# A mixture-of-experts stage: the always-on experts ahead of the routed ones, and the routing spread over their steps

## The chip, the cores and the metric

The kernel runs on one core of one Trainium2 chip. Its engines are PE (TensorE; its weight loads are shown as PEld), DVE (VectorE), ACT (ScalarE), POOL (GpSimd) and SP (SyncE, which issues transfers). The metric is the device time of one execution in microseconds (us), as the median of several runs; lower is better.

## The reference, cut to what matters

The kernel is a chain of eight stages (two cross-attentions, a state-space scan, two expert layers and others) over 2048 rows of 128 features, all in float32. The change touches the last stage only:

```python
logits = xt @ gate_w.T                                  # 2048 x 15
scores = softmax(logits)
topk_w, topk_idx = top_k(scores, 3)
topk_w = topk_w / (sum(topk_w) + 1e-20)
comb = zeros((T, 15)).at[arange(T)[:, None], topk_idx].add(topk_w)
h = einsum('td,efd->etf', xt, fc1_w) + fc1_b[:, None, :]
xh, g = h[..., :128], h[..., 128:]
a = gelu(g) * xh * geglu_mult[:, None, :]
yexp = einsum('etf,edf->etd', a, fc2_w) + fc2_b[:, None, :]
y = einsum('etd,te->td', yexp, comb)
# the shared expert, the same form with an inner width of 256, weight 1 for every row
return y + ys                                           # xt is layernorm(x), and x is added to the result
```

Every expert is computed for every row, and the weight `comb` is zero where an expert was not chosen. The shared expert of width 256 is stored as two experts of width 128, so there are NE = 17 experts, numbers 15 and 16 being the shared ones.

## The kernel before

The last stage is `shared_experts_stage`. The 2048 rows lie as 16 tiles of 128 rows (NT = 16), rows on partitions; four tiles form a chunk c of 512 columns. The stage is two blocks of code with a barrier of all engines between them (L1761 and L1866 are the lines of the blocks' ends).

First block. DVE gathers the row statistics (L160), ACT takes the root (L1775), DVE normalises the 16 tiles into `k.rs` (L1819), PE turns them into PSUM (L1791) and ACT copies them into `xT` (L1778), which holds all rows with features on partitions. PE makes the logits of all tiles (L1797). DVE then works out the routing: maximum and difference (L1827, L1828), after ACT's Exp (L1780) the softmax (L1830 to L1833), the three highest of each row (`top_experts`: MAX8 at L1023, MATCH_REPLACE8 at L1027, L1029, L1030), and their share (L1835 to L1838), which gives `comb`. PE turns the weights to have experts on partitions (L1801), ACT copies them (L1783), PE multiplies them with the 16 output biases `b2` (L1808), and DVE adds the product to the residual (L1844), which starts the accumulator `acc`.

Second block. SP loads the weights of the first two experts (L1871) and later one more after every expert (L1876). POOL makes the product of each expert's down weights with its multiplier (`w2`, L1895). There are 68 steps, one for each expert and chunk. In a step PE projects the next step's chunk up (`project_up`, L1922, two matmuls of 512 columns, which the trace shows as four), then this step's gated chunk down (L1936, four matmuls of 128 columns, shown as eight). ACT takes the Gelu of one half (L1910), DVE multiplies it with the other (`gate`, L1948, which runs one step ahead) and adds the step's result, weighted by `comb`, to the accumulator (L1959, four instructions). The buffers `up`, `dn`, `gl` and `a` are double. The engines' 17 experts are a first one, a counted loop (`Fori`) over pairs, and two last ones. At the end SP waits for the last step's sum and stores the result in four transfers of 256 KB (L1884).

The helper `reused(engine, semaphore, count)` is a wait that is left out where the count is zero or below. `Order` is a counter by which DVE waits for its own earlier instruction. The stage ahead of this one, `memory_stage`, is written out without a loop on all engines.

Of the kernel before, what the change touches and what calls it, by code (L numbers as in the profile page):

```python
# [13 lines left out]
ALU = mybir.AluOpType  # L14
# [5 lines left out]
P = 128  # L20
# [1715 lines left out]
def shared_experts_stage(nc, k):  # L1736

    NA = E1 + 1
    sem = lambda name: k.sem(f"s_{name}")
    with ExitStack() as ctx:  # L1740
# [6 lines left out]
        with ExitStack() as inner:  # L1747
            def isb(name, shape):
                return inner.enter_context(nc.sbuf_tensor(f"s_{name}", shape, F32))

            lg, score, picked = isb("logits", [P, NT, E1]), isb("scores", [P, NT, E1 + 5]), isb("picked", [P, NT, E1 + 5])
            values, red, b2, combT = isb("values", [P, NT, 8]), isb("reduced", [P, 3, NT]), isb("b2", [NA, P]), isb("weightsT", [NA, NT, P])
            std, rstd = isb("std", [P, NT]), isb("rstd", [P, NT])
            varied, std_made, norm_steps, xn_ready = (sem(n) for n in ("varied", "std_made", "norm_steps", "xn_ready"))
            turned = inner.enter_context(nc.psum_tensor("s_turned_p", [P, 4, 512], F32))
            lp = inner.enter_context(nc.psum_tensor("s_logit_p", [P, 512], F32))
            filled, steps, turned_s, xT_ready, logit_done, shifted, exp_ready, b2_loaded = (
                sem(n) for n in ("filled", "router_steps", "rows_turned", "xT_ready", "logit_done", "shifted", "exp_ready", "b2_loaded"))
            comb_ready, combT_done, combT_ready, bias_done, acc_ready = (
                sem(n) for n in ("comb_ready", "combT_done", "combT_ready", "bias_done", "acc_ready"))  # L1760
            with nc.Block() as block:  # L1761
                @block.sync
                def _(sp):
                    sp.dma_start(b2[:, :], k.dram["b2"]).then_inc(b2_loaded, 16)

                @block.gpsimd
                def _(pool):
                    pool.memset(score[:, :, :], -1.0).then_inc(filled, 1)
                    pool.memset(comb[:, :, :], 1.0).then_inc(filled, 1)

                @block.scalar
                def _(act):
                    act.preload_act_table_set("sqrt_and_others")
                    act.wait_ge(varied, 1)
                    act.activation(std[:, :], variances(k), ACT.Sqrt, bias=k.eps[:, :]).then_inc(std_made, 1)  # L1775
                    for c in range(4):
                        act.wait_ge(turned_s, c + 1)
                        act.activation(xT[:, c * 512:(c + 1) * 512], turned[:, c, :], ACT.Copy).then_inc(xT_ready, 1)  # L1778
                    act.wait_ge(shifted, 1)
                    act.activation(lg[:, :, :], lg[:, :, :], ACT.Exp).then_inc(exp_ready, 1)  # L1780
                    for c in range(4):
                        act.wait_ge(combT_done, c + 1)
                        act.activation(combT[:, 4 * c:4 * c + 4, :], turned[0:NA, c, :].rearrange("p (t n) -> p t n", n=P),  # L1783
                                       ACT.Copy).then_inc(combT_ready, 1)

                @block.tensor
                def _(pe):
                    for t in range(NT):
                        if t % 4 == 0:
                            pe.wait_ge(xn_ready, t // 4 + 1)  # L1790
                        mm = pe.transpose(turned[:, t // 4, t % 4 * P:(t % 4 + 1) * P], k.rs[:, t * P:(t + 1) * P], k.c["ident"])  # L1791
                        if t % 4 == 3:
                            mm.then_inc(turned_s, 1)
                    for t in range(NT):
                        if t % 4 == 0:
                            pe.wait_ge(xT_ready, t // 4 + 1)
                        mm = pe.matmul(lp[:, t * E1:(t + 1) * E1], xT[:, t * P:(t + 1) * P], k.c["gate"], start=True, stop=True)  # L1797
                    mm.then_inc(logit_done, 1)
                    pe.wait_ge(comb_ready, 1)
                    for t in range(NT):  # L1800
                        mm = pe.matmul(turned[0:NA, t // 4, t % 4 * P:(t % 4 + 1) * P], comb[:, t, 0:NA], k.c["ident"], start=True, stop=True)  # L1801
                        if t % 4 == 3:
                            mm.then_inc(combT_done, 1)
                    pe.wait_ge(b2_loaded, 16)
                    for t in range(NT):
                        if t % 4 == 0:
                            pe.wait_ge(combT_ready, t // 4 + 1)
                        mm = pe.matmul(turned[:, t // 4, t % 4 * P:(t % 4 + 1) * P], combT[:, t, :], b2[:, :], start=True, stop=True)  # L1808
                        if t % 4 == 3:
                            mm.then_inc(bias_done, 1)  # L1810
# [311 lines left out]
```

## Time and profile before

| | |
|---|---|
| median of three runs | 1596.8 us (1592.28 to 1598.43) |
| the profiled execution's own time | 1587.97 us |
| its span, first to last instruction | 1585.9 us |
| PE busy | 1255.7 us, 79% |
| DVE busy | 1025.6 us, 65% |
| ACT busy | 745.4 us, 47% |
| POOL busy | 437.5 us, 28% |
| mean granted clock of PE | 0.907 of full speed |
| the last stage in the span | 1363 to 1585.9 us |

All positions are in microseconds from the start of the span, in the one profiled execution. The busy shares are averages over eight stages with different limits, so they say little about one of them; the rows below are of the last stage, but where a group says otherwise. A granted clock of 0.50 is 1.2 GHz, one of 1.00 is 2.4 GHz.

### The profile page before, as it was taken

Reading aid. Unit: us, or ns where it says so; the run is one execution under the profiler, and the core shown is the slowest. Engines: PE = TensorE matmul, PEld = TensorE weight load, DVE = VectorE, ACT = ScalarE, POOL = GpSimd, SP = SyncE. Lnnn points to the kernel's source line nnn. Section 1 sums busy time; section 2 is a strip of 40 time slices with the busy share of each in tenths; the row PEclk is TensorE's granted clock in tenths of the full one; section 3 lists DMA queues with packets and bytes.
Section 4 is the critical chain, followed back from the end, with each engine's and each line's share of the span. In section 5 each row is a group of like instructions: output and inputs, shape, how many; then the busy total and the mean of one; then the engine's idle time right before and its main releaser. Section 6 shows DMA issues by size and latency. Waiting matters only on the chain. (4 is left out here: it accounts for less than half of the span.)

```text
span 1585.9 us, 43991 instructions
## 1 busy us (share of the span) xinstructions
PE 1255.7 (79%) x18120; PEld 945.5 (60%) x18120; DVE 1025.6 (65%) x2300; ACT 745.4 (47%) x1432; POOL 437.5 (28%) x372
## 2 busy tenths in 40 slices
PE   2999667664775599789975489999999986399997
PEld 2898522222554477667764377777777776256664
DVE  1999678996786699757645345554454552656665
ACT  1666577762455477556634343434343432322221
POOL 2565346671000466434401112121212120100000
PEclk9999878997998699979988799999999996599999
DMA  6000000000000000000000100000000000000001
GB/s 223 16 18 12 1 11 0 1 0 1 1 0 0 21 18 18 2 2 2 2 1 20 35 3 4 3 4 3 3 3 4 3 4 2 1 21 20 19 16 37
DMA packets 21298, 21.99 MB, mean 14 GB/s; under 512 B 2768, under 2 KB 19840, under 8 KB 20608
## 3 DMA queue, kind: packets, MB, share of 16 engines
q1 hardware_dynamic: 20832, 19.37, 4.2%
q8 instruction: 136, 2.23, 0.6%
q14 instruction: 42, 0.34, 0.1%
q10 hardware_dynamic: 288, 0.05, 0.0%
HBM read 16.72 MB, written 2.10 MB: 12 GB/s over the span
## 5 line engine op out<-in xcount | busy, mean ns | idle before, releaser
L1706 DVE TENSOR_TENSOR m_masked<-m_lower,all_pack_cst 128x1024 f32<-128x1024 f32 x64 | 78.4, 1225 | 101.0 <-PE m_lower L1520 100.1
L1922 PE MATMUL s_up<-s_xT,s_expert_weights 128*128 128x512 f32 x272 | 130.4, 603 | 3.5 <-DMA s_expert_weights<-in_experts_dram 3.5
L973 PE MATMUL b_y_bank<-b_states_c,all_pack_cst 128*128 128x512 f32 x128 | 77.6, 706 | 44.7 <-DVE b_states_c L927 43.3
L1636 POOL TENSOR_TENSOR m_q_factors<-all_pack_cst,m_c 128x512 f32<-128x512 f32 x16 | 16.8, 1048 | 343.6 <-DVE m_c L1683 343.6
L1910 ACT ACTIVATE s_gates<-s_up,s_expert_weights 128x512 f32<-128x512 f32 x68 | 46.7, 687 | 133.6 <-PE s_up L1922 133.6
L1616 ACT ACTIVATE m_inverse_T<-m_change 128x512 f32<-128x512 f32 x64 | 38.1, 596 | 118.7 <-PE m_change L1508 118.7
L733 POOL TENSOR_TENSOR b_inverse_u<-b_inverse,b_sqrt_delta_x 128x512 f32<-128x512 f32 x64 | 79.6, 1273 | 48.6 <-ACT b_inverse L802 47.5
L1948 DVE SCALAR_TENSOR_TENSOR s_gated<-s_up,s_expert_weights,s_gates 128x512 f32<-128x512 f32 x68 | 51.1, 751 | 63.4 <-ACT s_gates L1910 50.4
L1936 PEld LDWEIGHTS s_down<-s_down_weights,s_gated 128*128 128x128 f32 x544 | 71.3, 191 | 32.9 <-issue 32.0
L1457 PE MATMUL m_front<-m_hT,all_pack_w_e 128*128 128x128 f32 x512 | 82.1, 303 | 3.6 <-DVE m_q_products L1694 1.5
L1520 PE MATMUL m_lower<-m_inverse,m_k_products 32*128 32x64 f32 x2048 | 73.1, 278 | 11.8 <-ACT m_outT L1623 6.3
L919 DVE TENSOR_TENSOR_SCAN b_states<-b_a_bar,b_b_bank 128x512 f32<-128x512 f32 x64 | 77.8, 1215 | 0.5
L1520 PEld LDWEIGHTS m_lower<-m_inverse,m_k_products 32*128 32x128 f32 x2048 | 64.5, 188 | 19.6 <-issue 9.4
L1959 DVE SCALAR_TENSOR_TENSOR all_x_tiles<-s_down,s_weights,all_x_tiles 128x128 f32<-128x128 f32 x272 | 76.0, 343 | 0.2 <-PE s_down L1936 0.2
L387 POOL TENSOR_TENSOR a_probs<-a_probs,a_row_recip 128x1024 f32<-128x1024 f32 x32 | 60.6, 1896 | 54.7 <-DVE a_row_recip L496 54.6
L387 POOL TENSOR_TENSOR dc_probs<-dc_probs,dc_row_recip 128x1024 f32<-128x1024 f32 x32 | 60.0, 1896 | 50.1 <-DVE dc_row_recip L496 50.1
L1457 PEld LDWEIGHTS m_front<-m_hT,all_pack_w_e 128*128 128x128 f32 x512 | 67.5, 203 | 8.3 <-issue 3.8
L1936 PE MATMUL s_down<-s_down_weights,s_gated 128*128 128x128 f32 x544 | 71.8, 275 | 0.7 <-DVE s_gated L1948 0.7
L224 POOL TENSOR_TENSOR all_x_tiles<-all_x_tiles,all_sum_tiles 128x512 f32<-128x512 f32 x8 | 11.6, 1452 | 219.4 <-DVE all_sum_tiles L195 219.4
L1922 PEld LDWEIGHTS s_up<-s_xT,s_expert_weights 128*128 128x128 f32 x272 | 47.5, 195 | 38.2 <-issue 34.5
L973 PEld LDWEIGHTS b_y_bank<-b_states_c,all_pack_cst 128*128 128x128 f32 x128 | 25.0, 219 | 75.6 <-DVE b_states_c L927 61.6
L1596 ACT ACTIVATE m_exp<-m_front 128x512 f32<-128x512 f32 x64 | 38.6, 602 | 65.5 <-PE m_front L1457 65.5
(415 smaller groups left out, 3346.6 us busy)
## 6 DMA issues: line engine op xcount, KB each, us to landing
s_expert_weights<-in_experts_dram SPq DMA_DIRECT2D x17, 193.5 KB, 2.4
all_pack_w_e<-in_w_e_dram SPq DMA_DIRECT2D x1, 2056.0 KB, 18.7
a_context<-in_ctxT_dram SPq DMA_DIRECT2D x16, 128.0 KB, 2.3
dc_context<-in_ctxT_dram SPq DMA_DIRECT2D x16, 128.0 KB, 2.3
all_pack_w_d<-in_w_d_dram SPq DMA_DIRECT2D x1, 1408.0 KB, 15.6
all_rows<-in_rows_dram SPq DMA_DIRECT2D x1, 1088.0 KB, 8.6
all_pack_w_c<-in_w_c_dram SPq DMA_DIRECT2D x1, 1026.0 KB, 12.0
turned_rows<-all_x_tiles SPq DMA_DIRECT2D x4, 256.0 KB, 2.3
```

What stands on the lines that cost most here:

```text
L387: pool.tensor_tensor(pr[:, j, b, :, :], pr[:, j, b, :, :], rd[:, b, :].unsqueeze(2).to_broadcast([P, NPAIR, NK]), ALU.mult).then_inc(p_rea ...
L733: pool.tensor_tensor(w[:, s % SLOTS, :], inv[:, s % SLOTS, :], u[:, chunk(c)], ALU.mult).then_inc(w_ready, 1)
L919: dve.tensor_tensor_scan(h[:, s % 4, :], ab[:, s % SLOTS, :], bb[:, s % BANKS, :], 0.0, ALU.mult, ALU.add).then_inc(h_ready, 1)
L973: pe.matmul(yp[:, s // NSTATE % 2, :], k.c["ident"], hc[:, s % 4, :], start=False, stop=s % NSTATE == NSTATE - 1).then_inc(added, 1)
L1457: mm = pe.matmul(F[:, g % 2, a * P:(a + 1) * P], w[:, n * P:(n + 1) * P], hT[:, :], start=True, stop=True)
L1520: mm = pe.matmul(Yp[:, q, 64 * g:64 * g + 64].rearrange("p (b w) -> p b w", w=2 ** l), flat(gk[quad(q), j, 4 * g:4 * g + 4, :]), even_bloc ...
L1706: dve.tensor_tensor(Ym[:, :, :, :], Yp[:, :, 0:256].rearrange("p q (g n) -> p q g n", n=64), k.c[f"lvl{l}"].unsqueeze(1).unsqueeze(1).to_b ...
L1910: act.activation(gl[:, c % 2, :], up[:, c % 2, 1, :], ACT.Gelu, bias=w[j]["b1"][:, 1:2]).then_inc(g_ready, 1)
L1922: mm = pe.matmul(up[:, c % 2, h, :], w[j]["fc1"][:, h * F1:(h + 1) * F1], xT[:, c * 512:(c + 1) * 512], start=True, stop=True)
L1936: mm = pe.matmul(dn[:, c % 2, q * P:(q + 1) * P], a[:, c % 2, q * P:(q + 1) * P], w2[:, j, :], start=True, stop=True)
L1948: dve.scalar_tensor_tensor(a[:, c % 2, :], up[:, c % 2, 0, :], w[j]["b1"][:, 0:1], gl[:, c % 2, :], ALU.add, ALU.mult).then_inc(a_ready, 1)
L1959: ins = dve.scalar_tensor_tensor(acc[:, r], dn[:, c % 2, q * P:(q + 1) * P], flat[:, bass.ds(t * NE + e, 1)], acc[:, r], ALU.mult, ALU.add)
```

## The change

The two blocks become one. The order of the experts is 15, 16, 0 to 14 (`TURN`). The first two experts' weights are loaded at the start of the stage, ahead of `b2`. After the logits PE begins with the projections at once; the routing is cut into six pieces, which DVE runs in the steps 0 to 5, between `gate` of the next step and `mix` of this one. The shared experts' results need no weight, so their `mix` is one addition of 512 columns; the first one adds to the residual. The turning of the weights is done by chunk at the ends of the steps 8, 10, 12 and 14, the product with the biases at the ends of the steps 9, 11, 13 and 15, and DVE adds it to the accumulator in the steps 10, 12, 14 and 16. ACT copies the turned weights in the steps 9, 11, 13 and 15. The table of Exp is loaded ahead of the four copies, the one of Gelu right behind Exp. All loops are written out. The result is stored by chunk as soon as the last expert's sum of the chunk is there, in 16 transfers of 64 KB, half of them issued by SP and half by ACT. PSUM: `turned` now lies in the four banks of `up`, and the logits and turned weights share `lp`; the biases have `bp`.

The diff, cut to its core. Left out are declarations of tiles and semaphores, the turning and the logits on PE, the first part of ACT, POOL, and the bodies of `project_up`, `gate` and the six pieces, which hold the instructions of before.

```diff
     NA = E1 + 1
+    TURN = list(range(E1, NE)) + list(range(E1))
+    NSH = NE - E1
+    N = 4 * NE
+    BIAS = 4 * NSH
...
-        with ExitStack() as inner:
...
-            turned = inner.enter_context(nc.psum_tensor("s_turned_p", [P, 4, 512], F32))
-            lp = inner.enter_context(nc.psum_tensor("s_logit_p", [P, 512], F32))
...
+        up = ctx.enter_context(nc.psum_tensor("s_up", [P, 2, 2, 512], F32))
+        dn = ctx.enter_context(nc.psum_tensor("s_down", [P, 2, 512], F32))
+        lp = ctx.enter_context(nc.psum_tensor("s_logit_p", [P, 512], F32))
+        bp = ctx.enter_context(nc.psum_tensor("s_bias_p", [P, 512], F32))
+        turned = [up[:, c // 2, c % 2, :] for c in range(4)]
+        def store(eng, c, q):
+            eng.wait_ge(mixed, N - 4 + c + 1)
+            eng.dma_start(k.out.rearrange("t (g q) d -> q t g d", q=4)[q][:, 4 * c:4 * c + 4, :],
+                          acc[32 * q:32 * q + 32, chunk(c)].rearrange("p (g d) -> p g d", d=P)).then_inc(out_stored, 16)
+        with nc.Block() as block:
+            @block.sync
+            def _(sp):
+                for p in range(2):
+                    sp.dma_start(ew[:, p, :], k.dram["experts"][TURN[p]]).then_inc(e_loaded[p], 16)
+                sp.dma_start(b2[:, :], k.dram["b2"]).then_inc(b2_loaded, 16)
+                for p in range(2, NE):
+                    sp.wait_ge(dn_done, 4 * (p - 2) + 4)
+                    sp.wait_ge(a_ready, 4 * (p - 2) + 4)
+                    sp.dma_start(ew[:, p % 2, :], k.dram["experts"][TURN[p]]).then_inc(e_loaded[p % 2], 16)
+                for c in range(4):
+                    for q in (0, 1):
+                        store(sp, c, q)
...
+            @block.scalar
...
+                for n in range(N):
...
+                    act.activation(gl[:, c % 2, :], up[:, c % 2, 1, :], ACT.Gelu, bias=w[p % 2]["b1"][:, 1:2]).then_inc(g_ready, 1)
+                    if n - BIAS - 1 in (0, 2, 4, 6):
+                        b = (n - BIAS - 1) // 2
+                        act.wait_ge(combT_done, b + 1)
+                        act.activation(combT[:, 4 * b:4 * b + 4, :], lp[0:NA, :].rearrange("p (t n) -> p t n", n=P), ACT.Copy).then_inc(combT_ready, 1)
+                for c in range(4):
+                    for q in (2, 3):
+                        store(act, c, q)
+            @block.tensor
+                def weights_turned(c):
                     pe.wait_ge(comb_ready, 1)
+                    for t in range(4):
+                        mm = pe.matmul(lp[0:NA, column(t)], comb[:, 4 * c + t, 0:NA], k.c["ident"], start=True, stop=True)
+                    mm.then_inc(combT_done, 1)
+                def bias(c):
...
+                    pe.wait_ge(combT_ready, c + 1)
+                    reused(pe, bias_added, c)
+                    for t in range(4):
+                        mm = pe.matmul(bp[:, column(t)], combT[:, 4 * c + t, :], b2[:, :], start=True, stop=True)
+                    mm.then_inc(bias_done, 1)
+                project_up(0)
+                for n in range(N):
+                    if n < N - 1:
+                        project_up(n + 1)
+                    pe.wait_ge(a_ready, n + 1)
+                    pe.wait_ge(w2_ready, p + 1)
+                    reused(pe, mixed, n - 1)
+                    for q in range(4):
+                        mm = pe.matmul(dn[:, c % 2, column(q)], a[:, c % 2, column(q)], w2[:, p % 2, :], start=True, stop=True)
+                    mm.then_inc(dn_done, 1)
+                    if n - BIAS in (0, 2, 4, 6):
+                        weights_turned((n - BIAS) // 2)
+                    if n - BIAS - 1 in (0, 2, 4, 6):
+                        bias((n - BIAS - 1) // 2)
...
+                routing = [softmax, highest, lambda: mark(0), lambda: mark(8), keep, share]
+                def mix(n):
...
+                    dve.wait_ge(dn_done, n + 1)
+                    if p < NSH:
+                        dve.tensor_tensor(acc[:, chunk(c)], dn[:, c % 2, :], acc[:, chunk(c)] if p else k.xe[:, chunk(c)], ALU.add).then_inc(mixed, 1)
+                        return
...
+                    ins.then_inc(mixed, 1)
+                lower()
+                gate(0)
+                for n in range(N):
+                    if n < N - 1:
+                        gate(n + 1)
+                    if n < len(routing):
+                        routing[n]()
...
+                    mix(n)
+                    if n - BIAS - 2 in (0, 2, 4, 6):
+                        dve.wait_ge(mixed, n + 1)
+                        add_bias((n - BIAS - 2) // 2)
```

## Rows read from the trace of the kernel before

**Rows 1.** The loop's whole stretch: busy time and count by engine, then granted clock.

```profile
1395.80:1577.00 181.20, 180.50 (x816) 113.54 (x816) 120.33 (x336) 46.72 (x68) 6.78 (x17) 0.99 0.06 17
```

**Rows 2.** Chain that ended last: start, duration, what; its first pieces here and its last.

```profile
1393.32 2.42 DMA s_expert_weights<-in_experts_dram
...
1395.79 6.20 PE s_up L1922 x8
...
1575.81 1.17 PE s_down L1936 x8
```

**Rows 3.** Timeline, turning, logits, routing: start, duration, engine, line, operation, idle before and releaser.

```profile
1366.17 4.15 PE L1791 MATMUL s_turned_p<-all_pack_cst,all_sum_tiles 128*128 128x128 f32 x16 [21.00 <-DVE all_sum_tiles L1819]
...
1370.15 3.74 PE L1797 MATMUL s_logit_p<-all_pack_w_f,s_xT 128*128 128x15 f32 x32
...
1375.25 0.40 DVE L1830 TENSOR_REDUCE s_reduced<-s_logits 128x16 f32<-128x240 f32 x1 [0.47 <-ACT s_logits L1780]
...
1376.41 1.39 DVE L1023 MAX8 s_values<-s_scores 128x8 f32<-128x20 f32 x16
...
1378.05 0.09 DVE L1027 MATCH_VALUE_LOAD s_picked<-s_values,s_scores 128x8 f32 x1
...
1382.24 0.41 DVE L1838 TENSOR_TENSOR s_weights<-s_logits,s_reduced 128x240 f32<-128x240 f32 x1
```

**Rows 4.** Timeline, turning of the weights, bias product and its additions.

```profile
1382.70 5.85 PE L1801 MATMUL s_turned_p<-all_pack_cst,s_weights 128*16 128x128 f32 x32 [8.81 <-DVE s_weights L1838]
...
1387.72 0.59 ACT L1783 ACTIVATE s_weightsT<-s_turned_p 16x512 f32<-16x512 f32 x1 [0.80 <-PE s_turned_p L1801]
...
1388.59 0.59 ACT L1783 ACTIVATE s_weightsT<-s_turned_p 16x512 f32<-16x512 f32 x1 [0.29 <-PE s_turned_p L1801]
...
1391.46 0.69 DVE L1844 TENSOR_TENSOR all_x_tiles<-s_turned_p,all_residual_tiles 128x512 f32<-128x512 f32 x1 [0.20 <-PE s_turned_p L1808]
...
1392.35 0.69 DVE L1844 TENSOR_TENSOR all_x_tiles<-s_turned_p,all_residual_tiles 128x512 f32<-128x512 f32 x1 [0.20 <-PE s_turned_p L1808]
```

**Rows 5.** Busy time by window: logits, first steps; PEclk behind the engines.

```profile
1370.00:1372.00 2.00, 2.00 (x20) 2.00 (x18) 0.00 (x0) 1.63 (x2) 0.00 (x0) 0.97 0.00 0
...
1372.00:1374.00 2.00, 1.89 (x17) 1.79 (x16) 0.07 (x1) 0.25 (x1) 0.00 (x0) 0.89 0.00 0
...
1400.00:1401.00 1.00, 1.00 (x3) 0.37 (x2) 0.68 (x1) 0.29 (x1) 0.00 (x0) 0.57 0.00 0
```

**Rows 6.** Timeline, one step of the loop: gate, mix, and the next step's weight load.

```profile
1405.36 0.75 DVE L1948 SCALAR_TENSOR_TENSOR s_gated<-s_up,s_expert_weights,s_gates 128x512 f32<-128x512 f32 x1 [0.82 <-ACT s_gates L1910]
...
1406.03 1.12 DVE L1959 SCALAR_TENSOR_TENSOR all_x_tiles<-s_down,s_weights,all_x_tiles 128x128 f32<-128x128 f32 x4
...
1406.62 0.19 PEld L1936 LDWEIGHTS s_down<-s_down_weights,s_gated 128*128 128x128 f32 x1 [0.24 <-issue]
```

**Rows 7.** Timeline of the stage before, POOL beside DVE; and all `w2` products.

```profile
1354.02 1.64 POOL L224 TENSOR_TENSOR all_residual_tiles<-all_residual_tiles,all_sum_tiles 128x512 f32<-128x512 f32 x1 [1.35 <-DVE all_sum_tiles L195]
...
1354.58 1.63 DVE L195 TENSOR_TENSOR all_sum_tiles<-all_sum_tiles,all_rows 128x512 f32<-128x512 f32 x1
...
L1895 POOL TENSOR_TENSOR s_down_weights<-s_expert_weights x17: 398/399/401, 1395.8 to 1559.4; 128x128 f32<-128x128 f32 x17
```

**Rows 8.** Timeline of the end; then issue and landing of the stores, and issues by ACT.

```profile
1574.29 0.69 ACT L1910 ACTIVATE s_gates<-s_up,s_expert_weights 128x512 f32<-128x512 f32 x1 [1.92 <-PE s_up L1922]
...
1578.16 3.59 SPq L1884 DMA_DIRECT2D out_dram<-all_x_tiles  x4
...
L1884 SPq DMA_DIRECT2D out_dram<-all_x_tiles x4: 622/794/1244, 1578.2 to 1580.5; - x4
...
DMA to landing us min/median/max: 3.1/4.0/4.5
...
L256 ACTq DMA_DIRECT2D all_mask_terms<-all_mask_parts x6: 601/609/664, 8.4 to 11.6; - x6
```

**Rows 9.** Busy time of the stretch of `memory_stage`, which is written out.

```profile
1000.00:1363.00 363.00, 312.71 (x8481) 261.50 (x8479) 181.75 (x335) 135.44 (x252) 70.73 (x53) 0.93 0.01 3
```

More of the change, by code:

```diff
@@ L1746, in shared_experts_stage @@
         acc = k.xs
-        with ExitStack() as inner:
[L1748 to L1754, printed above, removed]
-            turned = inner.enter_context(nc.psum_tensor("s_turned_p", [P, 4, 512], F32))
-            lp = inner.enter_context(nc.psum_tensor("s_logit_p", [P, 512], F32))
[L1757 to L1798, printed above, removed]
-                    pe.wait_ge(comb_ready, 1)
[L1800 to L1810, printed above, removed]
-                @block.vector
-                def _(dve):
-                    aggregate(dve, Order(dve, varied, 1), k)
-                    norm = Order(dve, norm_steps, 1)
-                    dve.wait_ge(std_made, 1)
-                    norm(dve.reciprocal(rstd[:, :], std[:, :]))
-                    for t in range(NT):
-                        ins = dve.tensor_scalar(k.rs[:, t * P:(t + 1) * P], k.xe[:, t * P:(t + 1) * P], k.mv[:, 2 * t:2 * t + 1],
-                                                rstd[:, t:t + 1], ALU.subtract, ALU.mult)
-                        if t % 4 == 3:
-                            ins.then_inc(xn_ready, 1)
-                    order = Order(dve, steps, 13)
@@ new lines, in shared_experts_stage @@
+        lg, score, picked = sb("logits", [P, NT, E1]), sb("scores", [P, NT, E1 + 5]), sb("picked", [P, NT, E1 + 5])
+        values, red, b2, combT = sb("values", [P, NT, 8]), sb("reduced", [P, 3, NT]), sb("b2", [NA, P]), sb("weightsT", [NA, NT, P])
+        std, rstd = sb("std", [P, NT]), sb("rstd", [P, NT])
+        WX = width(EXW)
+        ew, w2 = sb("expert_weights", [P, 2, WX]), sb("down_weights", [P, 2, P])
+        gl, a = sb("gates", [P, 2, 512]), sb("gated", [P, 2, 512])
+        up = ctx.enter_context(nc.psum_tensor("s_up", [P, 2, 2, 512], F32))
@@ new lines, in shared_experts_stage @@
+        comb_ready, combT_done, combT_ready, bias_done, bias_added = (
+            sem(n) for n in ("comb_ready", "combT_done", "combT_ready", "bias_done", "bias_added"))
+        e_loaded = [sem(f"expert_loaded{j}") for j in range(2)]
+        w2_ready, up_done, g_ready, a_ready, dn_done, mixed, out_stored = (
+            sem(n) for n in ("w2_ready", "up_done", "g_ready", "a_ready", "dn_done", "mixed", "out_stored"))
+        w = [fields_of(ew[:, j, :], EXW) for j in range(2)]
+        flat = comb[:, :, :].rearrange("p t e -> p (t e)")
@@ L1833, in _, with highest, mark, keep @@
                     order(dve.tensor_tensor(score[:, :, 0:E1], lg[:, :, :], over(1), ALU.mult))
-                    top_experts(dve, order, filled, score, picked, values, lg[:, :, :], E1, 3, 5)
+                def highest():
+                    for t in range(NT):
+                        ins = dve.max(values[:, t, :], score[:, t, :])
+                    order(ins)
+                    order(dve.memset(values[:, :, 3:8], -1.0))
+                def mark(t0):
+                    for t in range(t0, t0 + 8):
+                        ins = dve.match_replace(picked[:, t, :], values[:, t, :], score[:, t, :], -2.0)
+                    order(ins)
+                def keep():
+                    order(dve.tensor_scalar(picked[:, :, 0:E1], picked[:, :, 0:E1], -2.0, None, ALU.is_equal))
+                    order(dve.tensor_tensor(lg[:, :, :], picked[:, :, 0:E1], score[:, :, 0:E1], ALU.mult))
+                def share():
                     order(dve.tensor_reduce(red[:, 2, :], lg[:, :, :], AX.X, ALU.add))
```

192 lines of the change are left out of this document (85 added, 107 removed).

## The prediction

> **What bounds the kernel now.** I read the page's shares first, but PE's 79% is a mean over eight stages, so the question is what ends last in the stage that is changed. The chain that ended last answers it for the loop [rows 2]: from 1395.79 us to the last product at 1575.81 us it is PE's up and down projections, without another engine between them. The window over the loop says the same: PE is busy 180.5 of 181.2 us at a granted clock of 0.99 [rows 1]. So inside the loop only PE's time counts, and ACT, DVE and POOL work for nothing there as long as they keep their turn.
>
> Ahead of the loop PE is not the bound. The timeline of the routing [rows 3] shows PE finished with the logits at 1370.15 + 3.74 = 1373.89 us. It then waits 8.8 us for DVE (the routing runs from 1375.25 to 1382.65 us), turns weights, multiplies biases [rows 4], and then waits for a load that is issued only behind the block's barrier, at 1393.32 us [rows 2]. The loop's first matmul starts at 1395.79 us. Between the logits and it lie 1395.79 - 1373.89 = 21.9 us. Behind the loop the last sum ends with the issue of the stores at 1578.16 us [rows 8], and the span ends at 1585.9 us: 7.7 us in which only transfers run.
>
> **The change part by part.** All sums are against this execution: span 1585.9 us, own time 1587.97 us, 2.1 us around the span. The median shown is 1596.8 us, 8.8 us above it; I carry the difference over to the median as it is.
>
> *Head.* The first projection needs `xT`, finished before the logits, free PSUM (ACT has copied `turned` by then), and expert 15's weights. These are issued at the stage's start near 1363 us and took 2.42 us to land where they are loaded now [rows 2], so they are there some 8 us early. PE goes on at 1373.9 us: -21.9 us.
>
> *The routing on DVE.* A loop step lasts 2.61 us for PE (four matmuls of 0.43 and eight of 0.11; 180.5 us less the slow start, over 68 steps). DVE's own issue distance for `gate` is 1406.03 - 1405.36 = 0.67 us [rows 6], and a shared `mix` is an addition of the size that took 0.69 us [rows 4]. The six pieces are, from the starts in the timeline: softmax 1376.41 - 1375.25 = 1.16, highest 1378.05 - 1376.41 = 1.64, the rest 1382.65 - 1378.05 = 4.60 in four pieces, 7.40 in all [rows 3]. DVE has 6 x (0.67 + 0.69) + 7.40 = 15.6 us to do in six steps that last 15.7 us for PE. That is full, but not over. What matters is whether a `gate` is late: the longest piece puts the next gate off by 0.67 + 1.64 + 0.69 - 2.61 = 0.39 us, and in the loop a gate ends at 1406.11 us, 0.51 us ahead of the weight load that reads it, at 1406.62 us [rows 6]. So cost 0. If every gate of the six steps comes 0.15 us too late it is 0.9 us, my upper end.
>
> *The turned weights and biases.* They are taken out of the head (already counted) and put on PE inside the loop, where nothing hides them. At full clock four turned tiles took 1388.59 - 1387.72 = 0.87 us (the distance of ACT's copies), and four bias products 1392.35 - 1391.46 = 0.89 us [rows 4]. Four times both: +7.0 us. The upper end is the whole turning as it ran at a lower clock, 5.85 us [rows 4], plus 4 x 0.89: +9.4 us. Their waits should be free: ACT's copy has a whole step between `weights_turned` and `bias`, and DVE's addition in the steps 10 to 16 makes 0.67 + 1.12 + 0.69 = 2.48 us of work beside PE steps of 2.61 + 0.9 us.
>
> *The slow start.* PE's clock falls between 1372 and 1374 us, while the 15-column logits run (window mean 0.89 after 0.97) [rows 5]. In the loop of now the first eight up-matmuls took 6.20 us, 0.78 each instead of 0.43 [rows 2]; the clock was low until about 1400.9 us (mean 0.57 from 1400 to 1401) [rows 5], 5.1 us after they began, which costs half of it, 2.55 us. The turning began at 1366.17 us [rows 3], and the clock had risen by 1370.1 us [rows 5], after 3.9 us. The changed loop pays 1.95 to 2.55 us where the old one paid 2.55: I take -0.3 us. If the clock doesn't fall at all, PE waits instead for the Gelu's table and the first gate, some 0.7 us, and the gain is -1.8 us, my lower end.
>
> *POOL's `w2` products at the head.* Two of them, 0.40 us each [rows 7], move to about 1366 us, beside DVE's normalising, which sets PE's turning. Beside a POOL instruction of 1.64 us a DVE addition with two SBUF inputs took 1.63 us where it takes 0.69 [rows 4, 7]. The normalising has one SBUF tensor as input, and no row shows it beside POOL; between 0 and 0.8 us I take +0.2, since most of its 16 instructions lie outside the 0.8 us.
>
> The Trainium skill says otherwise (SBUF — State Buffer, section "Who interferes with whom"): `tensor_scalar` can enter a mode that takes both port pairs, and then whoever issued first locks the other out for a whole instruction. By that rule this term would be +0.8 us and the sum -17.5 us.
>
> *The tail.* The first three chunks' stores now lie beside the loop; the last one starts at the last sum. SP issues in time. ACT issues eight transfers, but only after its last Gelu, 1574.29 + 0.69 = 1574.98 us [rows 8]. ACT's issues took 0.60 us each elsewhere, SP's stores of 256 KB 0.79 in the median [rows 8]. With 0.60 the eighth issue starts at 1574.98 + 7 x 0.60 = 1579.2 us. Landing took 3.1 us at least for 256 KB with others in flight [rows 8], a load 2.42 [rows 2]; for 64 KB I take 2.7. Behind the last landing (1580.5 + 4.5 = 1585.0) 0.9 us are left to the span's end. 1579.2 + 2.7 + 0.9 = 1582.8 instead of 1585.9: -3.1 us. Best case, issues that shrink with the size to a quarter of 0.62 and keep up with the sums, landing 2.42: 1578.13 + 0.16 + 2.42 + 0.9 = 1581.6, -4.3 us. Worst, 0.79 and 4.0: 1580.5 + 4.0 + 0.9 = 1585.4, -0.5 us.
>
> The Trainium skill (DMA: Bandwidth & Descriptors, section "Issuing engines are not separate DMA queues") has it that a second issuing engine saves only issue time. Here the late issuer is itself the second engine, so by this rule the gain comes from the early chunks alone, and the sum stays.
>
> *At nothing:* the loop written out (on PE the old one shows 0.7 us idle in 181 us [rows 1], nothing to win), the cheaper `mix` of the shared experts and the fixed columns (DVE waits for ACT in a step anyhow), `b2` behind two loads (needed 20 us later), the table of Exp (loaded while ACT waits for the turning).
>
> Sum: -21.9 + 0 + 7.0 - 0.3 + 0.2 - 3.1 = -18.1 us. Span 1567.8, own time 1569.9, median 1578.7 us.
>
> **The rivals.**
>
> *Stores queue on ACT.* The worst tail above: the ACT issues at 0.79 us each and the landing at 4.0 us. Gain 18.1 - 2.6 = 15.5, time 1581.3 us. For it: eight issues behind the last Gelu. Against it: the transfers are a quarter in size.
>
> *The routing takes PE's turn.* The pieces come between `gate` and `mix`, 15.6 of 15.7 us are full, and self-waits make a piece longer than in the old straight run. If each piece went to PE in full: +7.4 us, 1586.1 us. It decides from a lateness of 0.51 us per gate. Against it: the first two steps run at half clock and give DVE 2 us more.
>
> *POOL locks DVE out.* The 0.8 us case above: time 1578.7 + 0.6 = 1579.3 us.
>
> *The clock stays up through the logits and the start.* The 1.8 us case: 1578.7 - 1.5 = 1577.2 us. Against it: it was falling in the same instructions now.
>
> *Other side: the written-out code is not supplied in time.* PE, DVE, ACT fetch some three times the code of before (17 experts where there were 5 bodies). The gain is gone at 18.1 / 68 = 0.27 us per step; slower by 0.5% (8 us) needs 26.1 / 68 = 0.38 us. It would show in PE as idle time with no engine as releaser. At 0.45 us per step: 1578.7 + 30.6 = 1609.3 us. Against it: `memory_stage` is written out and PE there ran 8481 matmuls in 363 us, busy 312.7 us [rows 9], 23 per microsecond, where the new steps need 5.
>
> *The change doesn't do what it says.* Something else holds PE at the head, such as the expert's weights arriving late, and the barrier's time comes back there. Then only the tail is left: 1593.7 us.
>
> **How the numbers follow.** Chances: forecast 0.70, ACT queue 0.10, POOL 0.05, clock 0.04, routing 0.06, code supply 0.02, no effect 0.03. All bounds at their good ends: -21.9 - 1.8 + 7.0 - 4.3 = -21.0, time 1575.8; at their bad ends: -21.9 + 0.9 + 9.4 + 0.8 - 0.5 = -11.3, time 1585.5 us. Three runs of the same kernel lay 4.5 below to 1.6 above their median, which gives 1571.3 to 1587.1; I say 1571 to 1588. 0.5% is 8 us, about what a measurement of this kernel tells from no change, so faster means below 1588.8 us. All cases but the last two are faster, but runs spread: 0.92 faster, 0.05 the same, 0.03 slower.
>
> **What the changed kernel's profile would show.** The first up-projection starts within 1 us behind the logits, at a clock of 0.5 for 3 to 5 us. The steps are 2.61 us apart, also in steps 0 to 5; those of 8 to 15 are 3.5 us apart. The loop is PE's, from 1373.9 to about 1562 us. ACT's last store is issued 1 us behind the last sum, and the span ends 4.6 us behind it. The prediction is wrong if PE is idle in front of the down-projections of steps 1 to 6 (the gates), if it shows idle time without a releaser, or if the last landing comes over 4 us behind its issue.

## The result and the profile after

Twenty runs each: 1579.99 us in the median (1565.76 to 1597.21), against 1595.13 us (1583.13 to 1605.5) for the kernel before. The ratio is 0.9893, with a 95% interval of 0.9871 to 0.9914, so 17 us faster (14 to 21). The ratio leaves out four of the changed kernel's runs as slow (all at a mean granted clock of 0.900 or less) and none of the kernel before; over all twenty of each the medians lie 15.1 us apart. Forecast were 18.1 us and 1578.7 us.

The profiled execution, the fastest of the twenty, has a span of 1563.9 us, 22.0 us less than the one of before. Not all of that is the change: the last stage starts at 1358.49 us instead of 1363.04, 4.55 us earlier, behind code that is the same in both. From its first instruction to the end of the span the stage takes 205.41 us instead of 222.86: 17.45 us less. This length is what I compare below; the whole time varies by more than the effects that are in question.

The chain that ended last, kernel after (start, duration, what). L1839 is the turning, L1845 the logits, L1854 and L1881 the up and down projections, L1860 the turned weights, L1869 the bias product:

```profile
1365.79 3.81 PE s_logit_p L1845 x32
1369.61 4.87 PE s_up L1854 x8
1374.48 1.01 PE s_down L1881 x8
...
1396.37 0.98 PE s_logit_p L1860 x8
1397.34 1.91 PE s_up L1854 x4
1399.26 0.89 PE s_down L1881 x8
1400.15 1.08 PE s_bias_p L1869 x8
1401.23 1.91 PE s_up L1854 x4
...
1427.05 1.72 PE s_up L1854 x4
```

The logits end at 1369.60 us and the first up-projection starts there: the 21.9 us of before [rows 2, 3] are gone, and from there the chain is PE's without a gap. The plain steps are 2.61 us apart as before. But the small products cost more than their own duration: the up-projection behind each of them takes 1.91 us, not 1.72. From 1396.37 to 1427.05 us the eight steps with products take 30.68 us, 3.84 each; eight plain ones take 20.88, so the products cost 9.8 us.

Busy time by window, kernel after (PE, PEld, DVE, ACT, POOL, then granted clock, DMA share and GB/s):

```profile
1369.60:1372.00 2.40, 2.40 (x4) 1.00 (x4) 0.81 (x2) 1.46 (x2) 0.00 (x0) 0.50 0.00 0
1372.00:1374.50 2.50, 2.50 (x7) 0.96 (x6) 0.75 (x1) 0.92 (x2) 0.00 (x0) 0.96 0.00 0
1375.00:1555.00 180.00, 180.00 (x850) 115.20 (x849) 122.27 (x364) 47.22 (x70) 6.01 (x15) 1.00 0.07 18
```

The clock had fallen behind the logits here too, but it rose after some 2.5 us of projections, not after 5.1 as before [rows 5]: the first eight up-matmuls took 4.87 us instead of 6.20 [rows 2]. In the long stretch PE is busy 180.00 of 180.00 us.

Timeline, kernel after: normalising, `w2` products, and one step with a piece of the routing (gate, weight load, down-projection):

```profile
1360.46 4.46 DVE L1895 TENSOR_SCALAR all_sum_tiles<-all_residual_tiles,all_mean_var,s_rstd 128x128 f32<-128x128 f32 x16
...
1362.16 0.88 POOL L1807 TENSOR_TENSOR s_down_weights<-s_expert_weights 128x128 f32<-128x128 f32 x2 [3.08 <-DMA s_expert_weights<-in_experts_dram]
...
1380.86 0.74 DVE L1943 SCALAR_TENSOR_TENSOR s_gated<-s_up,s_expert_weights,s_gates 128x512 f32<-128x512 f32 x1
...
1381.83 0.19 PEld L1881 LDWEIGHTS s_down<-s_down_weights,s_gated 128*128 128x128 f32 x1 [0.24 <-DVE s_gated L1943]
...
1382.26 1.05 PE L1881 MATMUL s_down<-s_down_weights,s_gated 128*128 128x128 f32 x8
```

The normalising takes 4.46 us with two products of POOL inside it (4.19 us before). The first instruction of the logits starts 7.14 us behind the stage's start all the same (7.11 before). The gate of the second piece's next step ends at 1381.60 us, 0.23 us ahead of the weight load, where a plain step has 0.51 us [rows 6]: later than in a plain step, and not too late.

End of the span, kernel after; then the issues by ACT and the landings:

```profile
1556.70 4.73 ACTq L1781 DMA_DIRECT2D out_dram<-all_x_tiles  x8
...
1559.41 1.12 DVE L1954 SCALAR_TENSOR_TENSOR all_x_tiles<-s_down,s_weights,all_x_tiles 128x128 f32<-128x128 f32 x4 [0.22 <-PE s_down L1881]
...
L1781 ACTq DMA_DIRECT2D out_dram<-all_x_tiles x8: 373/440/465, 1556.7 to 1561.0; - x8
...
DMA to landing us min/median/max: 1.7/1.8/2.0
```

The last sum ends at 1560.53 us and the span 3.37 us later, instead of 7.77 us [rows 8]. An issue of 64 KB took 0.44 us on ACT and landed after 1.8 us in the median; 0.79 and 4.0 us were the stores of 256 KB [rows 8].

### The profile page after: what moved, and what is told of

It reads as the page before. It is cut to its first block and busy times, and to the rows that moved or that the text cites. A ratio compares the mean times of both kernels' runs of the same rounds, so it can differ in the third digit from the quotient of the medians.

```text
span 1563.9 us, 43429 instructions
## 1 busy us (share of the span) xinstructions
PE 1250.3 (80%) x18120; PEld 940.9 (60%) x18120; DVE 1021.2 (65%) x2275; ACT 745.9 (48%) x1432; POOL 437.7 (28%) x372
## 5 line engine op out<-in xcount | busy, mean ns | idle before, releaser
L1854 PE MATMUL s_up<-s_xT,s_expert_weights 128*128 128x512 f32 x272 | 130.1, 601 | 0.0
L1881 PEld LDWEIGHTS s_down<-s_down_weights,s_gated 128*128 128x128 f32 x544 | 71.2, 191 | 33.1 <-issue 30.9
L1881 PE MATMUL s_down<-s_down_weights,s_gated 128*128 128x128 f32 x544 | 71.9, 275 | 0.7 <-DVE s_gated L1943 0.7
L1854 PEld LDWEIGHTS s_up<-s_xT,s_expert_weights 128*128 128x128 f32 x272 | 47.1, 193 | 35.1 <-issue 34.7
L1954 DVE SCALAR_TENSOR_TENSOR all_x_tiles<-s_down,s_weights,all_x_tiles 128x128 f32<-128x128 f32 x240 | 67.0, 342 | 0.2 <-PE s_down L1881 0.2
```

The lines of the kernel that those rows point to most:

```text
L1854: mm = pe.matmul(up[:, c % 2, h, :], w[p % 2]["fc1"][:, h * F1:(h + 1) * F1], xT[:, chunk(c)], start=True, stop=True)
L1881: mm = pe.matmul(dn[:, c % 2, column(q)], a[:, c % 2, column(q)], w2[:, p % 2, :], start=True, stop=True)
L1954: ins = dve.scalar_tensor_tensor(acc[:, column(t)], dn[:, c % 2, column(q)], flat[:, t * NE + TURN[p]:t * NE + TURN[p] + 1], acc[:, column ...
```

## The experiments

Each kernel is the changed one with one edit, but where it says otherwise, and each row is one profiled execution. All numbers of the table are from the timelines, in us; "head" is from the stage's first VectorE instruction to the end of the logits, "steps" from there to the end of the last sum, "tail" from there to the end of the span.

```text
kernel                            head  of it logits  steps   tail  stage
before                           10.85      3.74     204.24   7.77  222.86
changed                          11.12      3.98     190.92   3.37  205.41
old stores                       14.34      6.85     191.02   7.99  213.35
routing ahead of the gates       14.38      6.85     198.84   3.39  216.61
before, loops written out        13.96      6.85     203.26   7.83  225.05
products as 128x128              11.08      3.86     188.40   3.42  202.90
longer pieces                    11.18      4.14     194.75   3.38  209.31
all stores on SP                 11.10      3.92     191.00   4.70  206.80
weights turned by VectorE        15.51      6.84     186.26   3.35  205.12
the same, PE warmed              15.95      6.85     185.72   3.39  205.06
the same, POOL waits             10.88      3.83     185.11   3.38  199.37
changed, once more               14.23      6.84     192.38   3.42  210.03
```

The logits are the same 32 matmuls in all of them, and they took either 3.7 to 4.1 us or 6.8: in the second case the granted clock was 0.50 through all of them. That happens to one kernel in one execution and not in the next ("changed" shows both), so head and steps are compared with it in view. "Before" with fast logits stands against "changed" with 222.86 and 205.41 us, 17.5 us less; with slow logits "before, loops written out" stands against "changed, once more" with 225.05 and 210.03 us, 15.0 us less.

**Old stores.** The four transfers of 256 KB behind the last sum, instead of the 16 by chunk.

```diff
-                for c in range(4):
-                    for q in (0, 1):
-                        store(sp, c, q)
-                sp.wait_ge(out_stored, 16 * 16)
+                sp.wait_ge(mixed, N)
+                for q in range(4):
+                    sp.dma_start(k.out.rearrange("t (g q) d -> q t g d", q=4)[q],
+                                 acc[32 * q:32 * q + 32, :].rearrange("p (g d) -> p g d", d=P)).then_inc(out_stored, 16)
+                sp.wait_ge(out_stored, 64)
```

> The changed kernel with the stores of before: four of 256 KB, issued by SP behind the last sum. The last stage of the changed kernel takes 205.4 us from its first instruction to the end of the span, 3.4 us of it behind the last sum. If the stores by chunk on two queues bring the 4.4 us by which this tail is shorter than the one of before, the stage is 209.8 us here and the end comes 7.8 us behind the last sum. Rival: the tail is short for another reason, such as fewer transfers in flight at the end; then the stage stays within 1 us of 205.4 us.

```profile
L1796 SPq DMA_DIRECT2D out_dram<-all_x_tiles x4: 622/792/1244, 1571.9 to 1574.3; - x4
...
DMA to landing us min/median/max: 3.1/4.2/4.6
```

The tail is 7.99 us, 4.6 us longer; the steps (191.02) are unchanged. The stage of 213.35 us is 3.6 us above the 209.8: 3.2 us are the head, where this execution's logits ran at half clock, the rest the tail and the steps. The new stores are worth 4.4 to 4.6 us.

**All stores on SP.**

```diff
-                    for q in (0, 1):
+                    for q in range(4):
                         store(sp, c, q)
...
-                for c in range(4):
-                    for q in (2, 3):
-                        store(act, c, q)
```

> The changed kernel with all 16 stores by chunk on SP. If the tail's gain comes from the early chunks, the one queue costs only the issue of two more stores behind the last sum, 0.5 to 0.6 us each: the end comes 4.4 to 4.6 us behind the last sum, against 3.4 in the changed kernel and 7.8 in the one before. Rival: the second queue brings most of it, and the end comes over 6 us behind the last sum.

```profile
L1781 SPq DMA_DIRECT2D out_dram<-all_x_tiles x16: 315/442/455, 1560.3 to 1568.8; - x16
...
DMA to landing us min/median/max: 1.6/1.8/1.8
```

The tail is 4.70 us, just above the 4.4 to 4.6 expected, and the rival falls: 1.3 us of the gain come from the second queue, the other 3.1 us of the 4.4 from storing by chunk. SP's issues start 0.49 us apart and fall behind the sums, so the last one starts 1.96 us behind the last sum instead of 0.44; it lands after 1.77 us instead of 1.98. The Trainium skill (DMA: Bandwidth & Descriptors, section "Issuing engines are not separate DMA queues") says that issuing from a second engine saves only the time of issuing. The trace agrees: the second queue saved 1.5 us of issuing and nothing in the landing.

**Routing ahead of the gates.**

```diff
                 lower()
+                for piece in routing:
+                    piece()
                 gate(0)
...
-                    if n < len(routing):
-                        routing[n]()
```

> The changed kernel with all six pieces of the routing on VectorE ahead of the first gate; TensorE still begins with two up-projections behind the logits. If the pieces lie hidden between gate and mix, undoing that alone costs what TensorE then waits in front of its first down-projection: the pieces take 7.4 us and the gate 0.7, so it starts some 4.7 us later, and the clock may fall in the wait (up to 2.5 us more): stage 210 to 212.6 us against 205.4. Rival: only TensorE's early start counts, and VectorE has room for the routing at the head as well: 205.4 us. Rival two: the pieces delay gates in the steps 0 to 5 as much as the routing costs in one stretch: also near 205.4 us, with the wait moved to one place.

Timeline, the first down-projection of this kernel, and its windows:

```profile
1392.37 2.08 PE L1881 MATMUL s_down<-s_down_weights,s_gated 128*128 128x128 f32 x8 [3.23 <-DVE s_gated L1943]
```

```profile
1389.00:1392.00 3.00, 0.13 (x1) 0.00 (x0) 2.79 (x14) 0.69 (x1) 0.00 (x0) 0.96 0.00 0
1392.00:1395.00 3.00, 2.63 (x9) 2.21 (x10) 1.49 (x3) 0.00 (x0) 0.00 (x0) 0.50 0.00 0
1395.00:1397.00 2.00, 2.00 (x4) 0.88 (x3) 0.17 (x1) 0.00 (x0) 0.00 (x0) 0.50 0.01 4
```

It starts 9.60 us behind the logits instead of 4.72: 4.9 us of waiting, where 4.7 were expected. Then the steps run at a clock of 0.50 until about 1398 us, behind 3.2 us in which PE was idle; the steps are 198.84 us, 7.9 us longer, of which the clock is some 3 us, more than the 2.5 allowed for. With the slow logits' 3.3 us taken off, the stage is 213.4 us, above the upper end of 212.6. Both rivals fall. Starting PE early is worth its full price only since the routing is cut into pieces.

**Longer pieces.** Eight MAX8 more, ahead of each piece.

```diff
                     if n < len(routing):
+                        for t in range(8):
+                            dve.max(spare[:, t, :], k.rs[:, 20 * t:20 * t + 20])
                         routing[n]()
```

> The changed kernel with eight more MAX8 instructions on VectorE (0.7 us, results unused) ahead of each of the six pieces. If VectorE in the steps 0 to 5 is full, as the sum of 15.6 us in 15.7 says, each piece now puts the next gate off by 0.67 + piece + 0.69 - 2.61 us, 4.1 us in all; with 0.5 us of slack TensorE loses 3.3 to 3.6 us, waiting for gates. From the end of the logits to the last sum it takes 190.9 us in the changed kernel; here 194.2 to 194.5 us. Rival: VectorE has room, as its busy share of 55% there suggests, and the time stays within 0.5 us of 190.9 us.

```profile
1387.23 1.05 PE L1882 MATMUL s_down<-s_down_weights,s_gated 128*128 128x128 f32 x8
...
1389.54 0.74 DVE L1944 SCALAR_TENSOR_TENSOR s_gated<-s_up,s_expert_weights,s_gates 128x512 f32<-128x512 f32 x1
...
1390.33 0.97 PEld L1882 LDWEIGHTS s_down<-s_down_weights,s_gated 128*128 128x128 f32 x8 [1.16 <-DVE s_gated L1944]
...
1393.55 0.97 PEld L1882 LDWEIGHTS s_down<-s_down_weights,s_gated 128*128 128x128 f32 x8 [1.17 <-DVE s_gated L1944]
```

Now the down-projections wait for the gates, in three steps by 0.3 us after a weight load held up 1.2 us; their distances there are 3.1 to 3.2 us instead of 2.61, and once more 3.1 two steps later. The steps took 194.75 us; 1.5 of the 3.8 us more lie ahead of the first down-projection, where the clock stayed low longer (the changed kernel, once more, has the same 1.5 us there without longer pieces), so 2.3 us are the pieces'. I had forecast 3.3 to 3.6: the first two pieces still fit into the slack. The rival falls. Its busy share of 55% was not read for these steps: a window over them (1375.2 to 1390.9 us, changed kernel) has VectorE busy 14.82 of 15.70 us, 94%, near the 15.6 of 15.7 in the prediction. Of 3.9 us more on VectorE (0.65 in each piece) 1.6 found room, in slack and slow start.

**Before, with the loops written out.** (The kernel before, all three `Fori` of the second block.)

```diff
-            with eng.Fori(1, NE // 2) as m:
+            for m in range(1, NE // 2):
```

> The kernel before with the loops of its second block written out, nothing else. The loop is TensorE's at 2.61 us per step with or without branches: the last stage stays at 222.9 us within 0.3 us, and TensorE shows no idle time without a releaser. Rival: branches or register counts cost something that the steps of 2.61 us hide, and the stage is over 1 us shorter; rival two: the code doesn't arrive in time, and it is longer.

```profile
1397.91 5.91 PE s_up L1922 x8
1403.82 0.89 PE s_down L1936 x8
1404.71 1.72 PE s_up L1922 x4
```

Same distances of 2.61 us. From the first up-projection to the last sum it is 182.06 us (1397.91 to 1579.97) against 182.34 (1395.79 to 1578.13), and the 0.28 us lie in the first eight matmuls (5.91 against 6.20). In these two executions writing out is worth nothing and costs nothing. The stage is 2.2 us longer, not within 0.3 us as expected: the logits at half clock add 3.1 us, and between them and the first projection it took 21.2 us instead of 21.9.

**Products as 128x128.** Turned weights and biases padded with zeros.

```diff
-        comb = sb("weights", [P, NT, NE])
+        comb = sb("weights", [P, NT, P])
...
-                        mm = pe.matmul(lp[0:NA, column(t)], comb[:, 4 * c + t, 0:NA], k.c["ident"], start=True, stop=True)
+                        mm = pe.matmul(lp[:, column(t)], comb[:, 4 * c + t, :], k.c["ident"], start=True, stop=True)
```

> The changed kernel with the turned weights and the biases padded to 128 experts: both products become 128x128 matmuls with weights of 128x128, with the values for the padding multiplied by zero. The pair of steps 8 and 9 takes 7.67 us in the changed kernel, 5.22 of it the two plain steps, so the two small products cost 2.45 us together and not the 1.76 forecast. If the change of the weights' shape (128 by 16, 16 by 128) is what costs at each passage between groups, the pair takes about 7.0 us here and the stage 202.7 us. Rival: any additional group of matmuls behind a wait costs the 0.1 us at each passage, whatever its shape: pair 7.67 us, stage 205.4 us.

```profile
1413.36 0.89 PE s_logit_p L1862 x8
1414.25 1.72 PE s_up L1856 x4
1415.97 0.89 PE s_down L1883 x8
1416.86 0.89 PE s_bias_p L1871 x8
1417.75 1.72 PE s_up L1856 x4
```

The surcharge is gone: 0.89 instead of 0.98 and 1.08 us for the products, and 1.72 instead of 1.91 for the projection behind. The pair takes 7.0 us, and the stage 202.90 us; the rival, that any group behind a wait costs as much, falls. So 2.5 to 2.8 us of the products' 9.8 were the price of a change of the weights' shape. In the changed kernel's trace the distance between two matmuls' starts is about 0.1 us longer at three places around the turned weights (into them, out of them, and behind the next matmul) and at four around the biases. The Trainium skill (TensorEngine Tiling (Array Packing), section "Key Properties") says that a change of tiling mode drains TensorE. A price at each change of shape would fit that, but the trace names shapes and not modes, so that it is this drain is not shown.

**Weights turned by VectorE.** Four transposes of 32x32 blocks put the weights onto the diagonal of 128x128 tiles, which POOL clears first (memset of 128x2048 behind the second `w2` product); the biases lie four times in `b2`. PE keeps four bias products.

```diff
+                def turn(g):
+                    if g == 0:
+                        dve.wait_ge(comb_ready, 1)
+                        dve.wait_ge(filled, 4)
+                    dve.transpose(diag[32 * g:32 * g + 32, :, 32 * g:32 * g + 32], comb[32 * g:32 * g + 32, :, :]).then_inc(combT_ready, 1)
-                        mm = pe.matmul(bp[:, column(t)], combT[:, 4 * c + t, :], b2[:, :], start=True, stop=True)
+                        mm = pe.matmul(bp[:, column(t)], diag[:, 4 * c + t, :], b2[:, :], start=True, stop=True)
```

> The weights are turned by VectorE (four transposes of 32x32 blocks into the diagonal of a 128x128 tile for each row tile, in the steps 6 and 7), with the biases stored four times, so that TensorE has only the four bias products left, as 128x128 matmuls. If TensorE alone bounds the steps, the small products' 9.8 us in the changed kernel become 4 x 0.89 = 3.6: from the end of the logits to the last sum 190.9 - 6.2 = 184.7 us. Rival: the four transposes (some 0.7 us each) make VectorE late in the steps 6 and 7, which have 0.67 + 0.69 + 1.4 = 2.76 us of work against 2.61, and a part of the gain, up to 3 us, is lost.

The steps took 186.26 us; the first down-projection came 6.12 us behind the logits instead of 4.72 (low clock), and without that it is 184.9, near the 184.7 expected. (The first bias product took 0.89 us, the three others 0.98, although their weights are 128x128; why is open.) But the head is 15.51 us, 1.2 us longer than the others' with slow logits. The timeline shows why:

```profile
1365.54 5.75 DVE L1889 TENSOR_SCALAR all_sum_tiles<-all_residual_tiles,all_mean_var,s_rstd 128x128 f32<-128x128 f32 x16
...
1367.72 1.88 POOL L1809 MEMSET s_diagonal<- 128x2048 f32 x1
```

The normalising takes 5.75 us beside POOL's memset of the diagonal tile. Of its sixteen instructions, which last some 0.34 us each, the one that starts just behind the memset (1367.79 us) lasts 1.90 us and ends at 1369.69, 0.08 us behind it.

**The same, with PE warmed** by two matmuls of 512 columns at the stage's start.

> As the one with weights turned on VectorE, and two matmuls of 512 columns (results unused) on TensorE at the start of the stage, where it waits 3.2 us for the normalised rows. The logits took 3.8 to 4.0 us in some executions at full clock and 6.6 in others at half clock. If the clock is up earlier because TensorE works earlier, the logits take under 4.1 us, and the first eight up-matmuls no longer than 5.0 us. Rival: the clock falls in the logits whatever comes ahead of them, and nothing changes but the delay of some 0.3 us.

```profile
1380.00:1382.00 2.00, 0.03 (x1) 0.00 (x0) 2.00 (x3) 0.60 (x1) 1.91 (x3) 1.00 0.04 8
...
1385.00:1389.00 4.00, 4.00 (x21) 4.00 (x20) 0.00 (x0) 0.60 (x1) 0.00 (x0) 0.50 0.00 0
1389.00:1392.00 3.00, 3.00 (x16) 3.00 (x16) 0.00 (x0) 0.00 (x0) 0.00 (x0) 0.50 0.00 0
```

The clock did rise, to 1.00 by 1380 us, but it was back at 0.50 before the logits, which took 6.85 us. PE waited 2.35 us there (1380.03 to 1382.38) for the normalising, which stood still beside the memset, so the trial is not clean. (The expectation's 6.6 us for slow logits is 6.84 or 6.85 in every trace that has them.) Whether an early start helps where nothing interrupts it stays open.

**The same, with POOL waiting** until all rows are normalised (without the warming).

```diff
+                pool.wait_ge(xn_ready, 4)
                 for p in range(NE):
```

> As the kernel with the weights turned on VectorE, but GpSimd begins its products and the memset of the diagonal tile only when all rows are normalised. There the normalising took 5.75 us beside a memset of 1.88 us and two products, 4.46 in the changed kernel, 4.19 alone. If GpSimd's work is what stretches it, it is back at 4.2 us here, the head (start of the stage to the end of the logits) is 10.9 us with the logits at full clock and 13.7 at half clock, and the stage takes 199 us in the first case and some 203 in the second, against 205.4 for the changed kernel with fast logits. Time 6 us below the changed kernel's. Rival: the stretch has another cause, such as the transfers at the stage's start, and stays.

```profile
1370.80 4.20 DVE L1890 TENSOR_SCALAR all_sum_tiles<-all_residual_tiles,all_mean_var,s_rstd 128x128 f32<-128x128 f32 x16
...
1375.07 0.76 POOL L1814 TENSOR_TENSOR s_down_weights<-s_expert_weights 128x128 f32<-128x128 f32 x2 [5.31 <-DVE all_sum_tiles L1890]
```

```profile
1408.34 0.89 PE s_down L1878 x8
1409.23 0.89 PE s_bias_p L1866 x8
1410.12 1.72 PE s_up L1857 x4
```

The normalising is back at 4.20 us, the head at 10.88, the stage at 199.37 us, 6.0 us below the changed kernel's 205.41 with logits that were fast as well. Time: 1568.77 us in the median of six runs (1563.91 to 1573.59), ratio to before 0.9829, interval 0.9791 to 0.9867. It beats both kernels. Against the changed kernel's runs beside it, below, it is 12 us faster and not 6; where the other half comes from stays open.

**Changed, once more,** on the same chip as the last one.

> The changed kernel once more, for comparison on the same chip: stage 205.4 us with the logits at full clock, 208 with them at half clock; 0.989 of the time of before.

1581.02 us in the median of eight runs (1574.64 to 1592.59), ratio 0.992, interval 0.9885 to 0.9955. The stage in its profile is 210.0 us and not 208: logits at half clock, and the first down-projection 6.26 us behind them. The logits here, and those of the kernel before with its loops written out:

```profile
1376.36 6.84 PE L1845 MATMUL s_logit_p<-all_pack_w_f,s_xT 128*128 128x15 f32 x32
```

```profile
1369.86 6.85 PE L1797 MATMUL s_logit_p<-all_pack_w_f,s_xT 128*128 128x15 f32 x32
```

The stages start at 1368.97 and 1362.75 us, so the logits start 7.39 us behind that here and 7.11 there.

## Why the prediction was right, and which of its terms missed

In the profiled executions, by the prediction's own terms:

```text
term                    forecast   measured
head                      -21.9      -21.9
routing on VectorE          0          0
small products             +7.0       +9.8
slow start                 -0.3       -1.2   (-1.3, and +0.1 of waiting for the first gate)
POOL at the head           +0.2        0     (the normalising is 0.3 longer)
logits (no term)            -         +0.3   (3.98 for 3.74 us)
tail                       -3.1       -4.4
sum                       -18.1      -17.4
```

- Head: exact. The weights landed 3.7 us after their issue, long before they were needed, and PE went on at once. In the pair with slow logits it is 21.2 us.
- Routing: the gates were late and within the slack, as worked out, and the two experiments show both ends: in one stretch it costs 7.9 us, and with 3.9 us more of it 2.3 us.
- Small products: the mis-sized term, 9.8 us for 7.0, beyond its upper end of 9.4. I took the durations from places where one product followed another of its kind, and the price lies in the passages to and from the projections. The run with full-size products shows that the shape is the cause. So the steps 8 to 15 were 3.84 us apart and not 3.5.
- Slow start: -1.3 us in this execution, where the clock rose after 2.5 us and my shortest row had 3.9. In the changed kernel, once more, the same eight up-matmuls took 6.43 us, against 6.20 and 5.91 in the two of before. So the gain is this execution's, not the change's, and that it fell on the forecast's side is luck.
- POOL at the head: the sixteen instructions took 0.27 us more, but in this execution PE's clock rose 0.3 us earlier in the turning and made up for it, and the logits' start moved by 0.03 us. The head's 0.3 us are the logits, at a mean clock of 0.89 instead of 0.95. Where the clock was 0.50 all through, the normalising's 0.3 us reach PE: the logits start 7.39 us behind the stage's start instead of 7.11. The rival goes by what the Trainium skill (SBUF — State Buffer, section "Who interferes with whom") says of `tensor_scalar`: whoever issued first locks the other out for a whole instruction. The memset agrees with that: the instruction behind its start ended with it, and the normalising grew by 1.56 us. The rival's size of 0.8 us was three times too high for the two products.
- Tail: 4.4 us, just beyond my best case of 4.3. The issues and landings shrank with the transfers' size, so the rival of the queue on ACT did not come up: eight issues of 0.44 us kept pace with the sums.
- Code supply: PE was busy 180.00 of 180.00 us in written-out steps; that rival falls, and so does "no effect".
- What the profile would show: the first up-projection came at once, the plain steps were 2.61 us apart and no gate held up a down-projection of steps 1 to 6. The span ended 3.4 us behind the last sum and not 4.6, and the clock was low for 2.5 us in one execution and some 6 in the other, where 3 to 5 were named.

The products' excess of 2.8 us and the gains at start and tail of 2.3 us nearly cancelled. The sum is better than its terms, and that is luck. In the pair with slow logits the tail and the products are the same, the other terms are -21.2, +0.5 for the start and +0.3 for POOL, and the sum is -15.0 us, nearer to the 15.1 us between the medians; the forecast's -18.1 is 3 us too much for it.

## What to carry to other kernels

Where an engine bounds a loop and waits ahead of it for a long serial computation on another, begin the loop with the iterations that don't need its result, and cut the computation into pieces about as long as the other engine has free in a step (here 2.61 - 0.67 - 0.69 = 1.25 us; a piece of 1.64 still fitted into the 0.51 us between a gate and its reader). Check the sum over these steps and the lateness of each piece. Small matmuls of another shape between large ones cost their passages as well as themselves: give them the full shape, or another engine. Compare stages, not whole times, where the difference is near the spread, and more than one execution of each.

## What the runs showed of the hardware

- The time of an execution follows the clock. A straight line through the changed kernel's 20 runs falls by 1.3 us of span for each 0.001 of the mean granted clock; the ends are 1595.4 us at 0.895 and 1563.9 us at 0.916. The logits alone differ by 2.9 us between executions of the same code.
- A memset by POOL, which reads nothing, stretched VectorE's `tensor_scalar` in float32 on SBUF: 4.20 us for 16 of them alone, 5.75 us with the memset of 1.88 us and the two products. Letting POOL begin only behind them removed that.
- Four 128x128 matmuls (eight instructions in the trace) cost PE 0.89 us between projections, and four with weights of 16 columns or 16 rows 9.8 / 8 = 1.2 us: the smaller shape is the dearer one.
